# Attention mixes in pairs, and context chunks turned two to a slot

## The edit

- Exponentials get a third buffer (`EX = 3`). Up to quarter 28, TensorE mixes two quarters one behind the other at the end of every second quarter, where it mixed one at the end of each.
- `raw` has two buffers, and they lie in the space of the two buffers of the context's high part. A unit's context is loaded at slot 4 of the unit two ahead of it, when the last key and value projection out of that buffer is done.
- The four chunks of a context are turned in twos at slots 10 and 12 (before: one each at 6, 8, 10 and 12), made into high parts in twos behind slots 13 and 14 (before: in the slot of their turn), and into low parts in twos at 15 and 16 (before: two slots behind their turn).
- The 44 quantising steps take nine slots of 16, and all from slot 65 to 73; the quantised weight is turned at slots 78, 81, 82 and 83 (before: 62, 64, 65, 67).
- In the last quarters, of the cross projection of batch 1 only the first group stays in the slots (122), the second moves behind the slots, and the second group of the self attention's output projection of batch 0 moves behind the last cross group. A mix from quarter 29 on waits until the copy of an earlier group of the same bank is out.

```diff
+EX = 3
+PAIRED = 28
...
-TURN = {slot_of(u, 0, 6 + 2 * c): (c, u + 2) for u in range(UNITS - 2) for c in range(C)}
-LOW_BEHIND = 2
+RELOAD, TURN = 4, {10: (0, 1), 12: (2, 3)}
+HIGH, LOW = {13: (0, 1), 14: (2, 3)}, {15: (0, 1), 16: (2, 3)}
+LAST_TURN = SLOTS * (UNITS - 2)
+
+def chunks_at(table, g):
+    return [(c, g2 // SLOTS + 2) for g2 in (g // SLOTS * SLOTS, g // SLOTS * SLOTS - SLOTS)
+            if 0 <= g2 < LAST_TURN for c in table.get(g - g2, ())]
...
-QUANT_SLOTS = [g for g in range(3, ALL_SLOTS) if g % 8 != 5][:QUANT_STEPS * C]
-WEIGHT_TURN = (62, 64, 65, 67)
+QUANT_IN = (2, 3, 4, 5, 6, 7, 8, 11, 14)
+QUANT_SLOTS = [g for g in range(3, 74) if g % SLOTS in QUANT_IN or g > 64][:QUANT_STEPS * C]
+WEIGHT_TURN = (78, 81, 82, 83)
...
-CROSS_1 = (122, 126)
+CROSS_1 = (122,)
...
-        raw = sb("raw", [P, UT, E])
+        with ExitStack() as until_turned:
+            raw = until_turned.enter_context(nc.sbuf_tensor("raw", [P, 2, UT, E], F32))
         ctxT_hi = sb("ctxT_hi", [P, 2, C, UK], F32R)
...
-        ex = sb("ex", [P, 2, UT, HG, TQ])
+        ex = sb("ex", [P, EX, UT, HG, TQ])
...
         def _(sp):
+            def last_use(u):
+                return max(NUM["K", C - 1, u], NUM["V", UT - 1, u]) + 1
             def reload_raw(u):
                 if u == 1:
                     sp.wait_ge(piece, NUM["T", C - 1, 0] + 1)
                 else:
-                    sp.wait_ge(turned, turned_at(C - 1, u - 1))
+                    sp.wait_ge(piece, last_use(u - 2))
...
-            reload_raw(2)
...
             for g in range(ALL_SLOTS):
+                if g % SLOTS == RELOAD:
+                    u = g // SLOTS
+                    if u + 2 < UNITS:
+                        reload_raw(u + 2)
+                    elif u + 2 == UNITS:
+                        sp.wait_ge(piece, last_use(u))
+                        sp.dma_start(wo_sb[1], weight(xWo)).then_inc(w_loaded["o", 1], 16)
                 if g in PLAN and PLAN[g][0] == "K":
                     move_keys(*PLAN[g][1:])
...
             def split_turned(c, u):
-                act.wait_ge(turned, turned_at(c, u))
+                act.wait_ge(turned, turned_at(C - 1, u))
...
             def exps(g):
-                if t == 0 and q >= 2:
-                    act.wait_ge(mixed, B + q - 1)
+                if t == 0 and q >= EX:
+                    act.wait_ge(mixed, B + q - EX + 1)
...
             def mix(q):
                 pe.wait_ge(scaled, q + 1)
+                if q > QUARTERS - C:
+                    pe.wait_ge(done["rows_1"], q - (QUARTERS - C))
...
                 if t == UT - 1 and q:
-                    mix(q - 1)
+                    if q <= PAIRED and q % 2 == 0:
+                        mix(q - 2)
+                    if q > PAIRED or q % 2 == 0:
+                        mix(q - 1)
...
             last = QUARTERS - 1
             pe.wait_ge(done["w_turned"], C)
-            cross(1, range(C - 2, C - 1))
+            cross(1, range(1, 2))
+            cross(1, range(2, 3))
             for t in range(UT):
                 if t == UT - 1:
                     self_proj(0, range(0, 1))
                 pe.wait_ge(last_scaled, t + 1)
                 ins = mix_tile(last, t)
             ins.then_inc(mixed, 1)
-            self_proj(0, range(1, 2))
             cross(1, range(C - 1, C))
-            self_proj(0, range(C // 2, C))
+            self_proj(0, range(1, C))
...
             def turn(c, u):
                 if c == 0:
                     dve.wait_ge(ctx_loaded, 16 * HG * u)
-                    if u >= 2:
-                        dve.wait_ge(piece, max(NUM["K", C - 1, u - 2], NUM["V", UT - 1, u - 2]) + 1)
```

More of the change, by code:

```diff
@@ L208, in perceiver_block @@
         ex_f = ex[:].rearrange("p n t j q -> p (n t j q)")
-        wkv_raw = ex_f.rearrange("p (c n) -> p c n", c=C)
+        wkv_raw = ex_f[:, 0:2 * C * E].rearrange("p (c n) -> p c n", c=C)
         wq = v[:, 1]
@@ L212, in perceiver_block @@
         qs = outT
-        wo_sb = (over_q[:], raw[:])
+        wo_sb = (over_q[:], raw[:, 0])
         aWq_sb = (over_planes[:], over_wkv[:, 0])
@@ L309, in perceiver_block @@
         ctx_blocks = ctx_in.rearrange("b (n d j) (i r) -> n b i d j r", n=UNITS_PER_B, d=D, i=HG)
-        blocks_raw = raw[:].rearrange("p t (q r) -> p (t q) r", r=P)
-        natural_raw = raw[:].rearrange("p t (m k) -> p t k m", k=C)
-        chunk_raw = raw[:].rearrange("p t (q a k) -> p k (t q) a", k=C, a=D)
+        blocks_raw = [raw[:, par].rearrange("p t (q r) -> p (t q) r", r=P) for par in range(2)]
+        natural_raw = raw[:, 1].rearrange("p t (m k) -> p t k m", k=C)
+        chunk_raw = [raw[:, par].rearrange("p t (q a k) -> p k (t q) a", k=C, a=D) for par in range(2)]
         fW_blocks = fW.rearrange("(d j) (i r) -> i j d r", j=D, i=HG)
@@ L361, in reload_raw @@
                 else:
-                    sp.wait_ge(turned, turned_at(C - 1, u - 1))
+                    sp.wait_ge(piece, last_use(u - 2))
                 for i in range(HG):
-                    sp.dma_start(blocks_raw[head_rows(i)], ctx_blocks[u % UNITS_PER_B, u // UNITS_PER_B, i]
+                    sp.dma_start(blocks_raw[u % 2][head_rows(i)], ctx_blocks[u % UNITS_PER_B, u // UNITS_PER_B, i]
                                  ).then_inc(ctx_loaded, 16)
@@ L391, in move_queries @@
                                  ).then_inc(q_moved[b], 16)
-            sp.dma_start(raw[:], context(0)).then_inc(first_loaded, 16)
+            sp.dma_start(raw[:, 1], context(0)).then_inc(first_loaded, 16)
             load_wkv(0, slice(0, 2 * P))
@@ L685, in exps @@
                 act.wait_ge(maxed, g + 1)
-                if t == 0 and q >= 2:
-                    act.wait_ge(mixed, B + q - 1)
+                if t == 0 and q >= EX:
+                    act.wait_ge(mixed, B + q - EX + 1)
                 for j in range(HG):
-                    ins = nc.scalar.activation(ex[:, q % 2, t, j], score[t][:, j * TQ:(j + 1) * TQ], ACT.Exp,
+                    ins = nc.scalar.activation(ex[:, q % EX, t, j], score[t][:, j * TQ:(j + 1) * TQ], ACT.Exp,
                                                bias=negmax[:, t, j:j + 1], accum_out=sums[:, q % 2, t, j:j + 1])
@@ L696, in _ @@
                     split_K(*PLAN[g][1:])
-                if g in TURN:
-                    split_turned(*TURN[g])
+                for c, u in chunks_at(HIGH, g):
+                    split_turned(c, u)
                 if g == NORM_T_OUT:
@@ L836, in mix_tile @@
                     ins = nc.tensor.matmul(att[b][D * j:D * j + D, m * TQ:(m + 1) * TQ],
-                                           vn[:, q % 2, t, j * D:(j + 1) * D], ex[:, q % 2, t, j],
+                                           vn[:, q % 2, t, j * D:(j + 1) * D], ex[:, q % EX, t, j],
                                            start=False, stop=True, skip_group_check=True)
@@ L1162, in turn @@
                     dve.wait_ge(ctx_loaded, 16 * HG * u)
-                    if u >= 2:
-                        dve.wait_ge(piece, max(NUM["K", C - 1, u - 2], NUM["V", UT - 1, u - 2]) + 1)
-                nc.vector.transpose(ctx_turned[:, u % 2, c].rearrange("p (j d) -> p j d", d=D), chunk_raw[:, c]
+                nc.vector.transpose(ctx_turned[:, u % 2, c].rearrange("p (j d) -> p j d", d=D), chunk_raw[u % 2][:, c]
                                     ).then_inc(turned, 1)
@@ L1387, in _ @@
                     drain_K(index, u)
-                if g - LOW_BEHIND in TURN:
-                    turned_low(*TURN[g - LOW_BEHIND])
+                for c, u in chunks_at(LOW, g):
+                    turned_low(c, u)
                 if t == 0 and q:
@@ L1392, in _ @@
                     nc.vector.reciprocal(rsums[:, (q - 1) % 2], sums[:, (q - 1) % 2]).then_inc(summed, 1)
-                if g in TURN:
-                    turn(*TURN[g])
+                for c, u in chunks_at(TURN, g):
+                    turn(c, u)
                 if g in WEIGHT_TURN:
```

## The computation

```python
# x: (2, 128, 512), ctx: (2, 2048, 512); 16 heads of 32
q = (layernorm(x) @ Wq + bq)                   # per batch 128 x 512
k, v = split(ctx @ Wkv + bkv)                  # per batch 2048 x 512 each
attn = softmax(q_h @ k_h.T / sqrt(32))         # per head 128 x 2048,
                                               # soft-maxed over the 128 queries
x = x + concat_h(attn @ v_h) @ Wo + bo
...                                            # self attention, on layernorm(x)
xd, wd = mx_quantise(x), mx_quantise(weight)   # blocks of 32, to a 6-bit grid
x = x + xd @ wd.T + bias
```

## Baseline

| what | before |
|---|---|
| median of 3 runs | 346.56 us (346.44 to 346.73) |
| profiled execution, its own time | 346.69 us |
| its span, first to last instruction | 345.0 us |
| TensorE busy | 333.9 us, 97% |
| VectorE busy | 256.7 us, 74% |
| ScalarE busy | 250.6 us, 73% |
| GpSimd busy | 50.9 us, 15% |
| mean granted clock of TensorE | 1.000 |
| share of TensorE in the chain that ended last | 89% |

### Profiler output for the unedited kernel

How to read it: one execution, slowest core, us unless ns; L and a number is a source line. 1 busy time by engine, 2 the same in 40 slices (tenths; PEclk the granted TensorE clock), 3 DMA queues, 4 the chain that set the end, 5 groups by cost and what they waited for, 6 DMA issues and landing times.

```text
span 345.0 us, 7433 instructions
## 1 busy us (share of the span) xinstructions
PE 333.9 (97%) x2580; PEld 266.2 (77%) x2580; DVE 256.7 (74%) x452; ACT 250.6 (73%) x1164; POOL 50.9 (15%) x61
## 2 busy tenths in 40 slices
PE   7989899999999999999999999999999999889996
PEld 7878678888888888888887788688788888636555
DVE  2898879985998699869876784478655755647993
ACT  3456299887889688879887598687899898935300
POOL 8003011111111111111111021111111111202000
DMA  7998931396439644993496549473634344840001
GB/s 255 293 273 207 206 79 38 96 202 147 101 88 201 150 98 104 196 269 93 105 202 205 162 128 219 101 275 78 210 96 101 91 102 112 251 175 1 2 0 61
DMA packets 43287, 49.78 MB, mean 144 GB/s; under 512 B 5097, under 2 KB 24817, under 8 KB 43121
## 3 DMA queue, kind: packets, MB, share of 16 engines
q1 hardware_dynamic: 43232, 49.30, 56.3%
q10 hardware_dynamic: 16, 0.00, 0.0%
HBM read 23.60 MB, written 0.52 MB: 70 GB/s over the span
## 4 chain that ended last, share of the span: by engine, by line
PE 89%; DVE 5%; ACT 4%; issue 1%; POOL 0%; POOLq 0%
PE score L829 14%; PE att L836 9%; PE proj L758 8%; PE proj L760 8%; PE proj L759 8%; PE proj L768 8%; PE proj L770 8%; PE proj L769 8%; ACT ex L689 2%; PE score L803 2%; PE score L776 2%; PE att L776 1%; DVE q0S L1224 1%; PE proj L993 1%; PE score L1011 1%
## 5 line engine op out<-in xcount | busy, mean ns | idle before, releaser
L689 ACT ACTIVATE ex<-score,negmax 128x128 f32<-128x128 f32 x512 | 181.4, 392 | 42.6 <-DVE negmax L1384 42.0
L689 ACT ACTIVATION_READ_ACCUMULATOR ex<-score,negmax 128x1 f32 x512 | 117.8, 230 | 0.0
L1384 DVE TENSOR_REDUCE negmax<-score 128x4 f32<-128x512 f32 x128 | 86.1, 680 | 30.1 <-PE score L829 30.1
L491 POOL TENSOR_TENSOR vn<-v,rsums 128x512 f32<-128x512 f32 x31 | 33.9, 1094 | 221.6 <-DVE rsums L1392 221.6
L768 PE MATMUL proj<-wkv_hi,ctxT_hi 128*128 128x512 f32 (+1 forms) x144 | 53.5, 371 | 1.5 <-DVE v L1192 1.5
L770 PE MATMUL proj<-wkv_hi,ctxT_lo 128*128 128x512 f32 (+1 forms) x144 | 53.2, 369 | 0.0
L769 PE MATMUL proj<-wkv_lo,ctxT_hi 128*128 128x512 f32 (+1 forms) x144 | 53.1, 369 | 0.0
L760 PE MATMUL proj<-ctxT_hi,wkv_lo 128*128 128x512 f32 x120 | 47.5, 396 | 0.0
L758 PE MATMUL proj<-ctxT_hi,wkv_hi 128*128 128x512 f32 x120 | 47.5, 396 | 0.0
L759 PE MATMUL proj<-ctxT_lo,wkv_hi 128*128 128x512 f32 x120 | 47.5, 396 | 0.0
L829 PE MATMUL score<-q1S,kS 128*128 128x256 f32 x192 | 35.3, 303 | 0.0
(11 more groups left out here) (255 smaller groups left out, 423.4 us busy)
## 6 DMA issues: line engine op xcount, KB each, us to landing
kS<-k_hi SPq DMA_DIRECT2D x120, 64.0 KB, 2.1
kS<-k_hi SPq DMA_DIRECT2D x60, 128.0 KB, 2.4
kS<-k_lo SPq DMA_DIRECT2D x58, 128.0 KB, 2.3
raw<-in_ctx SPq DMA_DIRECT2D x28, 256.0 KB, 5.0
raw<-in_ctx SPq DMA_DIRECT2D x1, 1024.0 KB, 5.0
ex<-in_L_xattn_Wkv SPq DMA_DIRECT2D x2, 512.0 KB, 7.2
v<-in_L_xattn_Wq SPq DMA_DIRECT2D x1, 1024.0 KB, 10.2
ex<-in_L_xattn_Wkv SPq DMA_DIRECT2D x1, 1024.0 KB, 11.9
```

The lines of the kernel that those rows point to most:

```text
L491: nc.gpsimd.tensor_tensor(vn[:, q % 2].rearrange("p t (j d) -> p t j d", j=HG), v[:, u % 2, :, m * P:(m + 1) * P].rearrange("p t (j d) -> ...
L689: ins = nc.scalar.activation(ex[:, q % 2, t, j], score[t][:, j * TQ:(j + 1) * TQ], ACT.Exp, bias=negmax[:, t, j:j + 1], accum_out=sums[:, ...
L1384: nc.vector.tensor_reduce(negmax[:, t], score[t][:].rearrange("p (j q) -> p j q", j=HG), AX.X, ALU.max, negate=True).then_inc(maxed, 1)
```

## On the chip

New time over old: 1.0227, so slower.

The changed kernel takes 354.88 us (median of 4 runs, 353.69 to 355.17) against 346.5 us before (346.1 to 346.73). The ratio is 1.0227, with a 95% interval of 1.0207 to 1.0248. That is about 7.9 us slower by the ratio and 8.4 us by the two medians, where 4.5 us faster was forecast.

What follows compares the result with a forecast made beforehand. The prediction took TensorE to bound the middle of the kernel. Its terms, 5.7 - 0.5 + 0.4 - 1.1 = 4.5 us gained, gave 342.1 us, with a range of 340.3 to 345.0 us.

Steps and rivals of the forecast that it cites:

- TensorE bounds the middle of the kernel: Four quarters from 84.47 us: TensorE busy throughout, VectorE busy 28.0 and ScalarE 28.1 of 32.9 us.
- a mix costs 0.41 us around its stream: In each 8.23 us quarter: streams sum to 7.81 us, the other 0.41 us is paid around the mix.
- 14 pairs save 5.7 us: Mixes 0 to 27: the second of each pair streams on behind the first, saving 0.41 us 14 times, 5.7 us.
- 0.5 us of it is lost to a nearly full ScalarE: Units 6 and 7: ScalarE is nearly full, so about 0.5 us of the pairs' gain does not come through.
- the denser context work costs 1.1 us: Context transposes, high and low parts in twos wait for VectorE's queue: 0.2 us for each of six units, about 1.1 us.
- The count of slots: Low parts made in slots 15 and 16 are ready just about when the value projection of slot 18 needs them.
- putting an output-projection group behind the last cross projection gives 0.4 us: Tail: that projection started at 306.87 us behind the group, its copy ended at 306.34 us; swapping gains about 0.4 us.
- The strongest way to a slower kernel: Low parts or reloaded contexts 1.3 us late in six units: 7.8 us lost, 5.6 us won, 348.8 us; slower: chance 0.06.

## Review

### Why the prediction was wrong

The main cause of the slowdown is the new place of the context load. Contexts are now loaded into the space of the context's high parts, which frees the room for a third buffer of exponentials, but a load can start only when the last projection out of that space is done, at slot 4 of a unit, and its first transpose is due at slot 10. In the same stretch the keys of slot 4 have to be moved before VectorE's step of slot 9. With the six loads left out and all else of the change kept, the kernel took 345.87 us against 354.88 us: the loads in this window cost 9.0 us. Before, a load was issued behind the key moves of slot 12, and had 10 slots until its first use, at slot 6 of the next unit. That the place costs, and not the load, shows in the kernel before with only the new slots of VectorE's and ScalarE's work: it makes the same loads, early, and took 348.49 us, 1.9 us more than before.

Neither another order nor another issuing engine helped, since the window is too short for the bytes. A context is four loads of 256 KB and a key move is 768 KB in eight copies; together about 1.8 MB, and the DMA engines moved 200 to 233 GB/s in that stretch, at a busy share of 0.95 to 1.25, so an estimate is 8 to 9 us of transfers from the first issue at 79.7 us on, and then the last copy has yet to land; VectorE wanted the keys at 87.7 us, 8.0 us after that issue, and had them at 90.4 us. With the key moves issued first, the loads started 6.4 us later; VectorE waited 5.6 us for keys and 11.8 us for contexts, in place of 14.8 us for keys alone, and the kernel took 358.3 us. With GpSimd issuing the loads, beside SyncE's key moves, it took 354.6 us, and the last key copy needed 5.58 us to land where 2.4 us is the median. The Trainium skill, "DMA: Bandwidth & Descriptors", section "Issuing engines are not separate DMA queues", says that DMAs of different issuers end up on the same 16 engines and interleave; the trace agrees, by those 5.58 us at a busy share of 1.00 to 1.07.

Point by point:

- That TensorE bounds the middle of the kernel: right for the kernel before (no idle time from 75 to 176 us), but the forecast took it to stay so. After the change TensorE stood idle 6.7 us in the same stretch.
- That a mix costs 0.41 us around its stream and 14 pairs save 5.7 us: the mechanism held, the size was off. Undisturbed pairs followed each other every 16.10 us instead of 16.45 us, 0.35 us for each, and the pairs alone took the kernel from 346.8 to 343.45 us, 3.3 us. The 0.41 us was all that one quarter holds besides its streams, and 0.06 us of it stays with the second mix of a pair. The Trainium skill, "TensorEngine Tiling (Array Packing)", section "Key Properties", says that changing the tiling mode drains TensorE. That weights of 32 columns back to back save 0.35 us for a pair agrees with it, though no run here tells a drain from other costs of the switch.
- That 0.5 us of it is lost to a nearly full ScalarE late in the kernel: of the 4.9 us that 14 undisturbed pairs would save, 1.6 us did not come through. Part of it went elsewhere, to VectorE's wait on key moves in the middle, which the faster TensorE brought onto the chain. How much ScalarE took was not isolated.
- That the denser context work costs 1.1 us, at VectorE alone: this is the step that failed. The count of slots looked at when VectorE would be free, and never at when its data would land; the moved load stood in the sum with no term at all, though it was named as the way to a slower kernel. The loads in their new place cost 9.0 us. The new slots alone, on the kernel before, cost 1.9 us, and not by 0.2 us in each unit: up to the first scores of unit 4 they cost nothing (167.7 us in both), and all of it behind. Loads and slots are not independent: with the loads left out, the last low parts come at 103.0 us and TensorE already waits up to 0.3 us for them, so there is no slack for a late key move to disappear in.
- That putting an output-projection group behind the last cross projection gives 0.4 us: this held, about 0.5 us by the traces. In both kernels the chain that ended last runs through the step in which VectorE takes the sums of the last quarter but one, as soon as ScalarE has finished them. From there to the end of the span it is 345.0 - 299.17 = 45.8 us before and 352.0 - 306.66 = 45.3 us after. The two runs with the old tail (pairs alone, new slots alone) have 45.8 us too, and the other four with the new tail 45.3 to 45.4 us. Before, then after:

```profile
299.17 0.25 DVE L1392 RECIPROCAL rsums<-sums 128x16 f32<-128x16 f32 x1 [0.29 <-ACT ex L689]
```

```profile
306.66 0.25 DVE L1411 RECIPROCAL rsums<-sums 128x16 f32<-128x16 f32 x1 [0.28 <-ACT ex L705]
```

Measured from the start of the last score, the rest of the span seems to have become longer, 45.0 us against 44.1 us. But one group of batch 1's cross projection moved from before that score to behind it, and a group holds TensorE for 0.86 us, by the starts of the last one and of what follows it in the kernel before:

```profile
306.87 1.02 PE L858 MATMUL proj<-raw,outT 128*128 128x512 f32 x2
...
307.73 1.88 PE L993 MATMUL att<-over_q,fw 128*128 128x512 f32 x4
```

The parts nearly add up: 346.5 - 3.3 (pairs) + 1.9 (new slots) - 0.5 (tail) + 9.0 (loads) = 353.6 us, against 354.9 us measured. The 9.0 us is itself the difference to the kernel without loads, so what is left over is that kernel's: 345.9 us, where 346.5 - 3.3 + 1.9 - 0.5 = 344.6 us. This 1.3 us was not isolated; each of the measured differences is known to about 0.6 us. The time without the pairs, 355.4 us, says that as long as the loads hold up VectorE the pairs gain nothing that can be told from the spread.

The strongest way to a slower kernel was given as contexts or low parts late by 1.3 us in each of six units, ending at 348.8 us. That named the right load, with a chance of 0.06 and a price too small, but not what comes late first: in the changed kernel VectorE never waited for a context; the loads held up the key moves, and the low parts came late behind them (TensorE waited 4.5 us for them, in 4 times).

### What to carry to other kernels

When a buffer is made to share space, ask first when its load may now start and when it is due, and sum the bytes of all transfers due in that window against the rate the trace shows when they pile up; here 1.8 MB at some 220 GB/s did not fit in front of a consumer 8 us away. A load that was free because it was early is not free when it is moved to its last possible moment, and here neither another order nor another issuing engine repaired that. And a gain of an always busy engine holds only as long as the engines that feed it keep slack: two changes that each take from the same slack must be priced together.

### What was not expected of the hardware

- Small copies within the core's memory (64 and 128 KB) take 2.1 to 2.7 us to land in the median. In the two cases read with a 1 MB load in flight the last key copy took 3.51 us, and 5.58 us where another engine issued the load.
- SyncE spends 0.62 to 0.67 us on each DMA that it issues back to back, so the eight copies of one key move take it 5.0 us, twice the time that one copy needs to land. Taking the loads' 2.6 us of issue off it still changed nothing here: the key moves were issued 1.4 us earlier and landed 0.7 us later, with the DMA engines at a share of 1.00 to 1.07.
- Leaving TensorE's stream of full-width weights for narrow ones (32 columns) and coming back costs about 0.35 us: two quarters took 16.10 us with their 64 narrow passes in one run, and 16.45 us with two runs of 32.
